# A two-layer attention and expert kernel on eight cores: head axis innermost, sums moved to TensorE, state matmuls in four pieces

## Chip, cores and metric

One Trainium2 chip (trn2), eight cores, one program on all of them. Each core has 16 of the 128 batches (512 tokens of 128 features), all in float32, and no core talks to another. The metric is the device time in microseconds of the slowest core.

## What is computed

Two layers, each attention and a mixture of experts, all with residuals:

```python
x = x + attn0(cond0(x, c))                  # 16 heads of 64, rotary, softmax over 32 steps
x = x + ffn0(cond0b(x, c))                  # 8 experts, top 2, and a shared one, hidden 256
x = x + attn1(cond1(x, c))
x = x + ffn1(cond1b(x, c))                  # 8 experts, top 2, hidden 256

# cond1: kx = modulated(x) as 16 heads of 8, each token by itself:
scores = einsum('bnhd,bnjd->bnhj', kx, kx) / sqrt(8); A = softmax(scores, -1)
out = modulated(einsum('bnhj,bnjd->bnhd', A, kx))
# attn1: 16 heads of 8, over the 32 steps of a batch:
h_kk = f * h_kk + beta * k k^T              # 8 x 8 per head, token
h_kv = f * h_kv + beta * k v^T
qs   = solve(h_kk + diag(lamb), q)          # 30 conjugate-gradient steps
o    = qs @ h_kv; og = rmsnorm(o * sigmoid(gate)); out = og @ Wo
```

## The kernel before

**Work.** Each engine has its own instruction stream, written out by hand, and runs it in order. Semaphore counters (`Steps`: a list of step names, `done(name)` is the value to wait for) tie the streams together. After attention of layer 0 the 512 tokens are two chunks of 256 (two tiles of 128 partitions each). There are four mixtures, layer 0 for chunks 0 and 1 and layer 1 for chunks 0 and 1, cut into 18, 18, 16 and 16 units; `units.to(n)` issues units up to n in a stream at this place. A unit is: two matmuls with 256 columns (L913, L914), a SiLU on ScalarE, a multiply on VectorE (L1663), two matmuls of 128 columns (L929), and every second unit a scaling on ScalarE and an addition on GpSimd (L1532). `BEFORE` and `BESIDE_S` say how many units go before which step; G0 is the first unit of layer 1. Hidden activations have a ring of three, so the up matmuls of unit u wait for the multiply of unit u - 3.

**Head attention (`k_` steps)**, once per chunk. Each token's 16 heads of 8 attend to one another. With heads in rows of 8 features, products over 9 of 16 head offsets are made on VectorE for tile 0 (`k_products`, L1811) and on GpSimd for tile 1 (L1552), summed over 8 features by reductions (L1817), and mirrored by ScalarE copies; maximum (L1827), subtraction, exponential, sum (L1838) follow; then products with the weights (L1848 on VectorE, L1559 on GpSimd, which also folds its half in two at L1564), reductions over offsets (`k_mix`, L1860) and a normalisation (L1866). PE transposes the result (`k_oT`), VectorE scales it (`k_xo`), PE multiplies by the output weights (`k_y`), VectorE scales (`k_y1`), and PE projects (`m_project`: L1049 and L947).

**States and solve (`m_` steps)**, once per chunk. VectorE writes the terms beta k k^T (48 upper cells of 64, `m_added`, L1925) and GpSimd, or VectorE (L1933), beta k v^T (64 cells) into `U_[token, tile, head, cell]`, so that a head's 112 cells are neighbours and the heads lie 112 apart. A scan (`m_span`, L1939) gives decay products, ScalarE spreads them to `blocks`. PE makes one matmul per head and tile (`m_states`, L1102), 128 x 128 weights by 112 columns, into all eight banks, and ScalarE copies them to `A` and `Hv` with heads innermost (`m_keep_k`, `m_keep_v`). On 8 x 9 systems for 32 (tile, head) pairs VectorE then does an elimination: per k a pivot (reciprocal, L1963), a column (L1969), products (L1992) and differences (L2006) row by row, while GpSimd does the last two rows (L1596, L1599). Back-substitution follows (L2024, L2033), tile by tile in turn. The outputs are products (L2039 for 5 of 8 rows, GpSimd L1606 for 3) and reductions (L2048). Then come gate (L2056), the square on ScalarE, a norm with a root by Newton steps (L1670 to L1686), and the normalised output (L2081).

**Order.** The elimination of chunk 0 is interleaved with head attention of chunk 1, that of chunk 1 with the output norm of chunk 0. After chunk 0's output is normalised, the `s_` steps (transpose, projection, t, z, router) make the input of its layer-1 mixture. The layer-1 input of chunk 0 also waited on PE for all states of chunk 1, which come before it in the queue:

```python
            m_forgets(1, 1)
            m_states(1, 0)
            m_states(1, 1)
            s_early(0)
            s_ogT(0)
            s_x3T(0)
```

The remaining units of layer 1 are spread over the solve of chunk 1 on VectorE from `G0 + 1` on, up to `G0 + 10` before its normalised output.

## Time and profile before

| | us |
|---|---|
| median of 3 runs | 339.96 (339.05 to 342.4) |
| the profiled execution | 339.71 |
| its span on core 4, the slowest | 338.1 |
| spans of the eight cores | 332.8 to 338.1 |
| PE busy | 227.2 |
| VectorE busy | 227.3 |
| ScalarE busy | 127.6 |
| GpSimd busy | 107.4 |

The span is from the first to the last instruction of a core; the profiled execution took 1.6 us more than it. Busy times of engines overlap. DVE is VectorE, ACT ScalarE, POOL GpSimd, PE TensorE. The granted clock is a share of full speed.

### The profile page before, as it was taken

To read this page: it belongs to the slowest core of one execution; us is meant where nothing else is said; L and a number is where in the kernel's file an instruction comes from. 1 tells how busy PE (TensorE), PEld (TensorE's weight loads), DVE (VectorE), ACT (ScalarE), POOL (GpSimd) and SP (SyncE) were. 2 spreads that over 40 slices of the span, in tenths; PEclk is the share of its full clock that TensorE was granted. 3 is DMA by queue.
4 is the path that set the end of the run, shared out by engine and by line. 5 is a ranking of instruction groups with operands and counts; after the bars stand their busy time and mean duration, and the time that the engine had idled before them with its cause. 6 is when DMAs were issued, how large, how long until landed. Compare 5 with 4: busy or idle time off the path is not lost.

```text
span 338.1 us, 5321 instructions; the slowest of 8 cores (332.8 to 338.1 us)
## 1 busy us (share of the span) xinstructions
PE 227.2 (67%) x1491; PEld 175.6 (52%) x1491; DVE 227.3 (67%) x499; ACT 127.6 (38%) x274; POOL 107.4 (32%) x107
## 2 busy tenths in 40 slices
PE   1559879988999876865953700280823777899894
PEld 1223546666789745753823700050811655688794
DVE  0118798895854437698389799999979768813431
ACT  1101343444744843631543550033432232236643
POOL 4013331323111123190239171374123604103123
PEclk9999979999999979599895965576785559599999
DMA  7999910000000003000000000000000000000000
GB/s 178 300 333 253 319 39 2 10 1 4 2 0 2 0 1 61 0 0 2 0 2 0 2 0 0 0 1 1 3 0 0 0 1 0 4 0 2 16 1 17
DMA packets 7673, 13.15 MB, mean 39 GB/s; under 512 B 4071, under 2 KB 6413, under 8 KB 6877
## 3 DMA queue, kind: packets, MB, share of 16 engines
q1 hardware_dynamic: 7645, 12.82, 12.9%
q8 instruction: 13, 0.21, 0.2%
q14 instruction: 15, 0.12, 0.1%
HBM read 12.31 MB, written 0.51 MB: 38 GB/s over the span
## 4 chain that ended last, share of the span: by engine, by line
PE 35%; DVE 32%; issue 19%; ACT 6%; POOL 4%; DMA 1%; DVEq 1%; POOLq 0%; ACTq 0%; SPq 0%
PE ps L913 7%; PE ps L914 6%; PE ps L929 6%; PE ps L230 5%; DVE shared L1848 3%; DVE shared L1925 3%; DVE shared L1992 3%; ACT L1252 2%; DVE shared L458 2%; DVE shared L452 2%; DVE p_hid L1663 2%; DVE shared L1811 2%; DVE shared L511 1%; ACT p_sil L1252 1%; DMA shared<-start 1%
## 5 line engine op out<-in xcount | busy, mean ns | idle before, releaser
L1663 DVE TENSOR_TENSOR p_hid<-p_sil,ps 128x256 f32<-128x256 f32 x68 | 27.8, 417 | 48.8 <-ACT p_sil L1252 48.7
L1252 ACT ACTIVATE p_sil<-ps 128x256 f32<-128x256 f32 x68 | 25.4, 384 | 48.5 <-PE ps L914 46.2
L929 PE MATMUL ps<-w_w,p_hid 128*128 128x128 f32 x144 | 24.1, 294 | 11.6 <-DVE p_hid L1663 10.4
L929 PEld LDWEIGHTS ps<-w_w,p_hid 128*128 128x128 f32 x144 | 22.0, 204 | 17.6 <-issue 16.0
L1102 PE MATMUL ps<-shared,w_w 128*128 128x112 f32 x128 | 18.2, 311 | 18.8 <-DVE shared L1933 9.6
L1102 PEld LDWEIGHTS ps<-shared,w_w 128*128 128x128 f32 x128 | 17.7, 226 | 19.9 <-issue 19.9
L1532 POOL TENSOR_TENSOR p_acc<-p_acc,p_scaled 128x256 f32<-128x256 f32 x16 | 12.6, 787 | 44.0 <-ACT p_scaled L1252 43.6
L230 PE MATMUL ps<-shared 128*128 128x512 f32 x48 | 25.3, 660 | 1.0 <-ACT shared L358 0.8
L929 PE MATMUL ps<-w_w_dn,p_hid 128*128 128x128 f32 x128 | 20.9, 289 | 5.4 <-DVE p_hid L1663 5.4
L929 PEld LDWEIGHTS ps<-w_w_dn,p_hid 128*128 128x128 f32 x128 | 19.6, 201 | 9.2 <-issue 7.6
L952 PE MATMUL ps<-w_ident,shared 128*128 128x128 f32 x12 | 3.2, 361 | 30.9 <-DVE shared L1866 24.7
L914 PE MATMUL ps<-p_yT,w_w 128*128 128x256 f32 x72 | 23.9, 417 | 0.0
L913 PE MATMUL ps<-p_yT,w_w 128*128 128x256 f32 x72 | 23.8, 415 | 0.0
L1532 POOL TENSOR_TENSOR p_res<-p_res,p_scaled 128x256 f32<-128x256 f32 x16 | 11.6, 726 | 37.8 <-ACT p_scaled L1252 37.6
L1252 ACT ACTIVATE p_scaled<-ps,p_cw 128x128 f32<-128x128 f32 x68 | 21.3, 370 | 3.3 <-PE ps L929 1.1
L913 PE MATMUL ps<-p_xnT,w_w_up 128*128 128x256 f32 x64 | 21.7, 424 | 0.0
L914 PE MATMUL ps<-p_xnT,w_w_up 128*128 128x256 f32 x64 | 21.2, 417 | 0.0
L1252 ACT ACTIVATE shared<-ps 128x256 f32<-128x256 f32 (+4 forms) x26 | 12.4, 518 | 20.4 <-PE ps L952 7.0
L1252 ACT ACT_TABLE_LOAD x13 | 16.7, 1283 | 6.1 <-PE ps L914 3.3
L952 PEld LDWEIGHTS ps<-w_ident,shared 128*128 128x128 f32 x12 | 1.5, 173 | 32.8 <-issue 32.8
L1252 ACT ACTIVATE w_w<-w_w,w_in_batch 128x512 f32<-128x512 f32 x16 | 10.2, 711 | 16.2 <-DVE w_w L1939 16.2
L914 PEld LDWEIGHTS ps<-p_yT,w_w 128*128 128x128 f32 x72 | 15.0, 208 | 2.4
(241 smaller groups left out, 536.8 us busy)
## 6 DMA issues: line engine op xcount, KB each, us to landing
w_w<-w SPq DMA_DIRECT2D x1, 2304.0 KB
w_w_up<-w_up SPq DMA_DIRECT2D x1, 2048.0 KB
shared<-w_qkv SPq DMA_DIRECT2D x1, 1536.0 KB, 8.9
late<-early_rows SPq DMA_DIRECT2D x1, 1183.0 KB, 12.2
w_w<-w SPq DMA_DIRECT2D x1, 1152.0 KB
w_w_dn<-w_dn SPq DMA_DIRECT2D x1, 1024.0 KB
shared<-w_out SPq DMA_DIRECT2D x1, 512.0 KB, 10.9
shared<-start SPq DMA_DIRECT2D x1, 353.0 KB, 4.2
```

What stands on the lines that cost most here:

```text
L230: last = nc.tensor.matmul(bank[:, j * 512:(j + 1) * 512], xnT[:, tile, :], w_qkv[:, part * INNER + j * 512:part * INNER + (j + 1) * 512], ...
L452: nc.vector.tensor_tensor(rc[:, i, :].rearrange("p (h f) -> p h f", f=HD), psum.rearrange("p (h f) -> p h f", f=HD), cos[:].unsqueeze(1).b ...
L913: nc.tensor.matmul(bank[:, 0:CH], wa, x_in, start=True, stop=True)
L914: nc.tensor.matmul(bank[:, CH:2 * CH], wb, x_in, start=True, stop=True).then_inc(up, 1)
L929: last = nc.tensor.matmul(tile_(DOWN_BANKS[u // 2 % 2], n), tile_(hid[:, u % RING, :], n), weights, start=(which == 0 and n == 0), stop=(w ...
L1102: last = nc.tensor.matmul(STATES[n][:, h, 0:KK + D1 * D1], blocks[:, n, h].rearrange("p b n -> p (b n)"), U_[:, n, h, :], start=True, stop ...
L1252: return nc.scalar.activation(out_, in_, func, **kw)
L1532: tt(total, before, scaled[:, at % 2, :], ALU.add).then_inc(acc, 1)
L1663: tt(hid[:, u % RING, :], sil[:, u % RING, :], UP_BANK[u % RING][:, CH:2 * CH], ALU.mult).then_inc(mul, 1)
L1848: tt(prod[:, (n * H1 + lo) * D:(n * H1 + hi) * D].rearrange("p (o h d) -> p o h d", h=H1, d=D1), sf[c][:, n, lo:hi, :].unsqueeze(3).broadc ...
L1925: last = tt(added, bk4[:, i, n, :].unsqueeze(2).broadcast_to(list(added.shape)), k4[:, j, n, :].unsqueeze(1).broadcast_to(list(added.shape ...
L1992: last = tt(products, A[c][:, k, i:, :], A[c][:, i, k:k + 1, :].broadcast_to([P, width, SYS]), ALU.mult)
```

## The change

**Heads innermost.** `kx`, `sf`, `U_` and the query of layer 1 have the head as the last axis, and some weights are permuted on the host to match. `U_` is `[token, tile, cell, head]` with 128 cells (full k k^T and k v^T), written by one VectorE instruction per tile (`m_added`), so that a head's cells lie 16 elements apart. States and solution systems are one array `VA` of 8 x 17 cells.

**Sums on TensorE.** The sum over 8 features is 8 accumulating matmuls with the identity per tile (`k_scores`), the sum over 16 offsets 16 matmuls per tile that also transpose (`k_oT`), the sum over 8 rows of the outputs 8 matmuls (`m_summed`). The probabilities are normalised ahead of the weighted product (`k_probs`) instead of the mixture behind it.

**GpSimd.** Its head attention products, U terms, query, elimination rows and output products go to VectorE. It keeps the additions of the experts, the forgets and one power.

**States in pieces.** `m_states` makes 8 heads of one tile at a time (four pieces per chunk) into two banks of PSUM each, in turn; ScalarE copies a piece in one instruction (`m_keep`).

**Elimination.** Products and differences take blocks of several rows, at most two blocks per k (`TOP_ROWS`); the back-substitution is done for both tiles at once. The `m_elimination` generator hands out single steps (32 in all).

**Order.** On PE, the output sum and the layer-1 input of chunk 0 are put between the state pieces of chunk 1; on VectorE the output of chunk 0 is normalised before the diagonal of chunk 1, and ten units of chunk 0's layer-1 mixture are interleaved in the solve of chunk 1.

```diff
+TOP_ROWS = 3, 2, 1, 4, 3, 2, 1
...
+        def k_scores(c, n):
+
+            pe.wait_ge(*k_dve[c].done(f"prod{n}"))
+            if n:
+                pe.wait_ge(*k_act[c].done("x2T"))
+            bank, size = SCORE_BANKS[n], OFF * H1
+            for d in range(D1):
+                at = (n * D1 + d) * size
+                last = nc.tensor.matmul(bank, ident[:], prod[:, at:at + size], start=(d == 0), stop=(d == D1 - 1))
+            last.then_inc(k_pe[c](f"sc{n}"), 1)
...
         def k_oT(c):
+            pe.wait_ge(*k_act[c].done("sf1"))
+            for n in tiles:
+                pe.wait_ge(*k_dve[c].done(f"ap{n}0"))
+                for o in range(H1):
+                    if o == H1 // 2:
+                        pe.wait_ge(*k_dve[c].done(f"ap{n}1"))
+                    last = nc.tensor.matmul(tile_(M_BANK[0], n), prod[:, (n * H1 + o) * D:(n * H1 + o + 1) * D], ident[:],
+                                            start=(o == 0), stop=(o == H1 - 1))
+            last.then_inc(k_pe[c]("oT"), 1)
...
+            for h in range(HALF_HEADS):
+                last = nc.tensor.matmul(state[:, h, :], blocks[:, n, first + h].rearrange("p b n -> p (b n)"), U_[:, n, :, first + h],
+                                        start=True, stop=True)
+            last.then_inc(m_pe[c](f"st{piece}"), 1)
+
+        def m_summed(c):
+
+            if c == 0:
+                pe.wait_ge(*m_act[-1].done("q"))
             else:
+                pe.wait_ge(*s_act[c - 1].done("res"))
+            for i in range(D1):
+                if i in (0, D1 // 2):
+                    pe.wait_ge(*m_dve[c].done(f"op{2 * i // D1}"))
+                terms = Hv[c][:, i].rearrange("p j (n h) -> p n j h", n=NC)
+                last = nc.tensor.matmul(SUM_BANK, ident[:], terms, start=(i == 0), stop=(i == D1 - 1))
+            last.then_inc(m_pe[c]("osum"), 1)
...
             m_states(0, 0)
             m_states(0, 1)
+            k_scores(1, 0)
+            m_states(0, 2)
+            k_scores(1, 1)
+            m_states(0, 3)
             k_oT(1)
             k_y(1)
             m_project(1)
...
             m_forgets(1, 1)
+            s_early(0)
+            m_summed(0)
             m_states(1, 0)
+            s_ogT(0)
             m_states(1, 1)
-            s_early(0)
-            s_ogT(0)
             s_x3T(0)
             s_t(0)
+            m_states(1, 2)
             s_z(0)
+            m_states(1, 3)
             s_znT(0)
             s_r1(0)
+            units.to(SUMMED + 1)
+            m_summed(1)
...
+            for part, (rows_, many, width, products) in enumerate(rows_below(c, k)):
+                tt(products, A[c][:, k, rows_.start:, :].unsqueeze(1).broadcast_to([P, many, width, SYS]),
+                   A[c][:, rows_, k, :].unsqueeze(2).broadcast_to([P, many, width, SYS]), ALU.mult).then_inc(S(f"p{k}{part}"), 1)
...
+            m_outputs(0, 0)
+            m_outputs(0, 1)
             m_added(1, 0)
...
+            m_gate(0)
             m_span(1, 1)
...
+            s_norm(0)
+            s_norm_mean(0)
+            s_norm_guess(0)
+            s_norm_step(0, "w0")
             m_added(1, 1)
...
+            for step in ROOT_STEPS[1:]:
+                s_norm_step(0, step)
+            s_normalize(0)
+            m_query(1)
+
+            second = m_elimination(1)
             m_diagonal(1)
```

## Rows read from the trace of the kernel before

**Rows 1.** Five stretches: busy us (instructions) per engine, granted PE clock, DMA share, GB/s

```profile
126.00:172.00 46.00, 33.72 (x168) 26.47 (x168) 32.44 (x50) 20.05 (x58) 17.70 (x14) 0.89 0.07 12
172.00:205.00 33.00, 11.77 (x76) 10.20 (x74) 30.18 (x32) 14.74 (x26) 16.62 (x7) 0.72 0.00 1
205.00:252.00 47.00, 18.08 (x94) 14.34 (x94) 43.41 (x109) 10.33 (x22) 17.24 (x17) 0.68 0.00 1
252.00:298.00 46.00, 30.39 (x128) 23.38 (x128) 36.26 (x125) 14.28 (x32) 14.24 (x17) 0.63 0.00 1
298.00:338.00 40.00, 34.47 (x221) 30.37 (x220) 11.48 (x34) 20.33 (x58) 10.16 (x14) 0.99 0.03 8
```

Their columns after the stretch's length are PE, PEld, DVE, ACT and POOL.

**Rows 2.** Timeline of VectorE: start us, us, line, operation, output and input, count

```profile
176.97 5.92 DVE L1925 TENSOR_TENSOR shared<-shared 128x512 f32<-128x512 f32 x2
...
190.14 0.59 DVE L1827 TENSOR_REDUCE shared<-shared 128x16 f32<-128x256 f32 x1
...
228.39 0.35 DVE L1963 RECIPROCAL late<-late 128x32 f32<-128x32 f32 x1
...
251.17 0.43 DVE L2056 SCALAR_TENSOR_TENSOR shared<-shared 128x256 f32<-128x256 f32 x1 [0.17 <-DVE shared L2048]
251.51 0.61 DVE L1951 TENSOR_TENSOR shared<-shared,p_lam 128x256 f32<-128x256 f32 x1
...
282.17 1.49 DVE L2039 TENSOR_TENSOR shared<-shared 128x1280 f32<-128x1280 f32 x1 [0.17 <-DVE shared L2033]
...
297.06 0.42 DVE L2081 TENSOR_TENSOR shared<-shared 128x256 f32<-128x256 f32 x1
```

**Rows 3.** VectorE groups by shape, 120 to 300: busy us, mean ns, idle before them

```profile
L1860 DVE TENSOR_REDUCE shared<-shared 128x64 f32<-128x1024 f32 x4 | 7.5, 1882 | 0.1
...
L1817 DVE TENSOR_REDUCE shared<-shared 128x144 f32<-128x1152 f32 x4 | 5.3, 1339 | 0.1
...
L2048 DVE TENSOR_REDUCE shared<-late 128x128 f32<-128x1024 f32 x2 | 3.7, 1876 | 1.8 <-POOL late L1606 1.8
```

**Rows 4.** Timelines of VectorE and of GpSimd, head attention of chunk 0

```profile
130.50 3.14 DVE L1811 TENSOR_TENSOR shared<-shared 128x1152 f32<-128x1152 f32 x1
...
145.15 2.32 DVE L1848 TENSOR_TENSOR shared<-shared 128x1024 f32<-128x1024 f32 x1
...
147.73 2.77 DVE L1848 TENSOR_TENSOR shared<-shared 128x1024 f32<-128x1024 f32 x1
...
129.86 2.57 POOL L1552 TENSOR_TENSOR shared<-shared 128x1152 f32<-128x1152 f32 x1 [6.56 <-ACT shared L1252]
...
143.09 3.31 POOL L1559 TENSOR_TENSOR shared<-shared 128x1792 f32<-128x1792 f32 x1 [1.25 <-ACT shared L1252]
```

**Rows 5.** Timeline of VectorE, two dependent instructions in the second elimination

```profile
271.37 0.23 DVE L1992 TENSOR_TENSOR shared<-shared 128x64 f32<-128x64 f32 x1
271.70 0.23 DVE L2006 TENSOR_TENSOR shared<-shared 128x64 f32<-128x64 f32 x1
```

**Rows 6.** PE: two stretches as in rows 1, four timeline rows, one group

```profile
137.00:142.00 5.00, 5.00 (x16) 4.37 (x17) 2.56 (x7) 2.55 (x7) 0.73 (x1) 0.50 0.00 0
142.00:156.00 14.00, 9.61 (x52) 7.30 (x52) 12.62 (x14) 6.24 (x17) 9.30 (x5) 0.99 0.00 0
...
137.95 1.06 PE L913 MATMUL ps<-p_yT,w_w 128*128 128x256 f32 x2
...
142.70 0.60 PE L913 MATMUL ps<-p_yT,w_w 128*128 128x256 f32 x2
...
165.08 0.53 PE L1049 MATMUL ps<-w_wfb,shared 128*128 128x32 f32 x4
...
183.36 5.37 PE L1102 MATMUL ps<-shared,w_w 128*128 128x112 f32 x32 [8.28 <-DVE shared L1925]
...
L1102 PE MATMUL ps<-shared,w_w 128*128 128x112 f32 x128 | 18.2, 311 | 18.8 <-DVE shared L1933 9.6 <-DVE shared L1925 9.2
```

**Rows 7.** ScalarE group by shape, 120 to 300

```profile
L1252 ACT ACTIVATE late<-ps 128x512 f32<-128x512 f32 x2 | 1.2, 588 | 0.0
```

More of the change, by code:

```diff
@@ L794, in mixing_phase @@
-    m_act = steps("m_act", "fbt sqk sqq k q v gT gate db0 db1 hk0 hk1 hv0 hv1")
-    ELIM = ("ri0 col0 " + " ".join(f"p{k} t{k} d{k} ri{k + 1} a{k} col{k + 1}" for k in range(LOW - 2))
-            + f" t{LOW - 2} a{LOW - 2} ri{LOW - 1} col{LOW - 1} ri{LOW} col{LOW} t{LOW} a{LOW} ri{D1 - 1}")
-    BACK = " ".join(f"{what}{k}{n}" for k in range(D1 - 1, 0, -1) for what in ("bt", "bx") for n in tiles)
+    k_pe = steps("k_pe", "x2T kx sc0 sc1 oT y")
+    k_dve = steps("k_dve", "xk kx0 kx prod0 prod1 max sub sum rsum probs ap00 ap01 ap10 ap11 xo y1")
@@ L1995, in m_products @@
[L1995 to L2011 removed]
+            if k:
+                dve.wait_ge(*S.done(f"d{k - 1}1" if k + TOP_ROWS[k - 1] < D1 else f"d{k - 1}0"))
+            else:
+                dve.wait_ge(*S.done("q"))
@@ new lines, in m_step, with m_elimination @@
+        def m_step(c, k):
+            m_products(c, k)
+            yield
+            m_differences(c, k)
+            yield
+            m_pivot(c, k + 1)
+            yield
+            if k + 1 + TOP_ROWS[k] < D1:
+                m_differences(c, k, 1)
+                yield
+            if k + 2 < D1:
+                m_column(c, k + 1)
+                yield
+        def m_elimination(c):
+            m_pivot(c, 0)
+            yield
+            m_column(c, 0)
+            yield
+            for k in range(D1 - 1):
+                yield from m_step(c, k)
@@ L2255, in then @@
+            for n in tiles:
+                for which in range(2):
+                    next(first)
+                    next(first)
+                    k_weighted(1, n, which)
+            for _ in range(7):
+                next(first)
+            k_xo(1)
+            for _ in range(5):
+                next(first)
+            k_y1(1)
+            for _ in range(5):
+                next(first)
             m_gates(1)
-            m_products(0, 4)
-            m_differences(0, 4)
+            next(first)
@@ L2360, in then @@
-            s_weights(0, "kept")
-            units.to(G0 + 2)
-            m_back(1, 3)
-            s_weights(0, "sum")
-            m_out_of_above(1, 3)
-            s_weights(0, "over")
-            m_back(1, 2)
-            s_weights(0, "weights")
-            m_out_of_above(1, 2)
-            units.to(G0 + 3)
-            m_back(1, 1)
-            m_out_of_above(1, 1)
-            m_outputs(1)
-            units.to(G0 + 4)
-            m_summed(1, 0)
-            units.to(G0 + 5)
-            m_summed(1, 1)
+            for _ in range(7):
+                next(second)
@@ new lines, in then @@
+            s_logits(0)
+            next(second)
+            units.to(G0 + 1)
+            next(second)
+            s_weights(0, "differences")
+            next(second)
+            s_weights(0, "compared")
+            next(second)
+            units.to(G0 + 2)
+            s_weights(0, "ranks")
+            next(second)
+            s_weights(0, "kept")
+            next(second)
+            s_weights(0, "sum")
+            units.to(G0 + 3)
+            next(second)
+            s_weights(0, "over")
@@ new lines, in then @@
+            next(second)
+            s_weights(0, "weights")
+            ahead_of = G0 + 3
+            for at, _ in enumerate(second):
+                if at % 3 == 2:
+                    ahead_of += 1
+                    units.to(ahead_of)
+            m_rhs(1)
+            for k in range(D1 - 1, 0, -1):
+                m_back(1, k)
+                m_out_of_above(1, k)
+                if k % 3 == 1:
+                    ahead_of += 1
+                    units.to(ahead_of)
+            m_outputs(1, 0)
```

625 lines of the change are left out of this document (210 added, 415 removed).

## The prediction

> **What bounds the kernel now.** I read the stages first: busy time of each engine in five stretches [rows 1]. Before 126 us nothing is edited. From 126 to 298 VectorE (DVE) is busy 142 of 172 us, and in 172 to 252 it has 73.6 of 80, TensorE (PE) 30. In the last 40 us PE has 34.5, VectorE 11.5. So VectorE's in-order queue sets the middle, the expert units on PE the end. Next, VectorE's order of time gives milestones [rows 2]: first term of U of chunk 0 at 176.97, first maximum of chunk 1 at 190.14, last pivot of chunk 0 at 228.39, gate of chunk 0 at 251.17, diagonal of chunk 1 at 251.51, its output products at 282.17, its normalised output at 297.06 (ends 297.48). Then the rates, and what GpSimd (POOL) does to them.
>
> **Rates.** VectorE over contiguous runs takes 0.15 us + 1.05 ns an element: 256 elements 0.42, 1280 in 1.49 [rows 2]. Waiting for nothing, it starts 0.08 us before its predecessor ends (251.51 against 251.60 [rows 2]); behind its direct predecessor's result, 0.10 after [rows 5]. Reductions with a long stride are dear: 1024 elements 1.88; over neighbours, 1152 in 1.34 [rows 3].
>
> The product at 130.50 took 3.14, ending 1.2 us after GpSimd's instruction ended at 132.43; that at 145.15 ended 1.1 after GpSimd's at 146.40 [rows 4]. The formula gives 1.36 and 1.22 alone: VectorE stood still meanwhile. The Trainium skill (SBUF — State Buffer, Who interferes with whom) says that a DVE instruction with two SBUF inputs and a GpSimd instruction that reads SBUF exclude each other. By that rule, the trace agrees, deleting GpSimd's work hands its time back to VectorE.
>
> A float32 matmul is two records here: 128 records of the state line [rows 6] for its 64 matmuls. Two records of 256 columns took 1.06 us where the granted clock was 0.50 (1.2 GHz) and 0.60 where it was 0.99 (2.4 GHz) [rows 6]; less what the pipeline overlaps, a 256-column matmul costs 0.85 or 0.43, a 128-column one 0.43 or 0.22. So a state piece (8 of 128 columns) is 3.4 or 1.8, a score sum (8 of 144) 3.8 or 2.0. After an idle stretch PE starts at the low level: 32 records of 112 columns took 5.37 us after 8.28 idle [rows 6], against 3.0 at the high rate.
>
> **Part by part**, against the span of 338.1.
>
> (a) Head attention of chunk 0, to the projection at 165.08 [rows 6]. VectorE loses product 3.14, weighted products 2.32 + 2.77 [rows 4] and 0.4, sums 2 x 1.34, mixing 2 x 1.88 [rows 3] and 2 x 1.1 (576 elements at that rate), normalise 0.42: 17.7. It gains products 2 x 1.36, weighted ones 4 x 1.22, probabilities 0.69: 8.3. So 9.4 less on VectorE. But PE gains 16 score matmuls of 144 columns (3.9 us at 2.4 GHz) and 32 of 128 columns (7.0) that add the weighted products and stand in its queue as one block before the units. PE was busy 33.7 of 46 us here [rows 1]. Step by step: scores end near 137, maximum 140, weighted products 146.5 to 152, PE reaches the block when the multiply of unit 28 is done, 150.6 to 152.8, and leaves it at 157.8 to 160; then two units instead of one and the projection: 163 to 166. Change 0 (-2 to +2).
>
> (b) To the maximum of chunk 1. U's terms cost VectorE 5.92 [rows 2] and, unblocked, some 1.5; now one contiguous product of 2048 per tile, 2.3 each. Products, sums and query: some 5 against 2.7 + 0.4. VectorE is through at 185.5. Now the maximum waits for PE: from 179.3 pieces 0 (3.4, low level) and 1 (2.0), score sum (2.0), piece 2 (1.8), score sum (2.0), 190.7, and ScalarE's (ACT's) copies: 191.2. Change +1 (-1.6 to +3).
>
> (c) To the gate of chunk 0, 61.0 before. VectorE, start to start: rest of head attention 9.0; elimination: ten products and ten differences of 4608 elements each, 11.1, columns 1.4, pivots 2.2, diagonal 0.5, thus 15.2 with all gaps filled, 19.7 with none; 17.5 here, between other instructions. Back-substitution and right-hand side 3.2, norms of chunk 1 1.7, keys 0.7, scan 1.1, output products 2.3, waits (state copy, exponential, projections, GpSimd's forgets) 3.5: 39.0. Then the output sum: 8 matmuls of 256 columns, from the low level; 4.4 remain behind the last product, and U (2.2) hides in them. 43.4 against 61.0. Gone are the mixing reductions, strided U (two stretches), GpSimd's rows with their blocking, its outputs for which VectorE waited 1.8, and two reductions of 1.88 [rows 3]. Change -17.6.
>
> (d) Gate of chunk 0 to diagonal of chunk 1, 0.3 before. Here the change gives back. The normalisation of chunk 0, formerly spread in the second elimination, runs first: scan 1.1, norm sum and steps, U 2.2: 7.4. Meanwhile PE stands: behind state piece 0 its queue holds the transpose of that output, then piece 1, projection, t, piece 2, z, piece 3. VectorE's next instruction is the diagonal, which needs ScalarE's copy of piece 3, and the whole elimination is queued behind it. After the idle stretch, by the rates above and at 2.4 GHz from piece 1's end on: transpose and copy 0.8, piece 1 3.4, projection 1.1 and copy 0.6, t and residual 1.2, piece 2 1.9, z 1.0, piece 3 1.9, copy 1.2 (1024 elements, by the 512-element copy's 0.59 [rows 7]): 13.1. So 20.5 against 0.3: +20.2.
>
> (e) To its output products, 30.7 before: elimination 19.7 with open gaps, right-hand side and back-substitution 6.0, router and ten expert multiplies of chunk 0 4.8: 30.5, less 1 for gaps they fill, plus 1 for units not ready. Before stood norm steps and waits on GpSimd. The units now start in the solve, near 267 instead of 274, but the later part can't use it, see (g). Change -0.2.
>
> (f) To the normalised output, 15.3 before: products 2.5, last four sums 1.9, gate and square 1.0, norm sum 0.7, nine chained steps at 0.19 + 0.10 2.6, a unit's multiply 0.3, product 0.4: 9.4. -5.9.
>
> (g) Then 40.6 us. The places in the queues of chunk 0's last units and all units of chunk 1 are unedited: 0, plus 1 if PE enters it at the low level.
>
> Sum: 0 + 1 - 17.6 + 20.2 - 0.2 - 5.9 + 1 = -1.5, so 336.6. The profiled execution took 1.6 more than its span, and lies 0.25 under the median: 338.4, and with half a microsecond for PE's new wait chains **339 us**, no change.
>
> **Rivals.** (1) PE mostly at 2.4 GHz: (a) -2, (b) -2.6 from my value, output sum -1, chain in (d) -3: -8.6, **330**, 20%. For: (a) keeps PE busier. Against: in 252 to 298 it had 0.63 of full clock [rows 1].
>
> (2) Gaps fill better: both eliminations near 15.2 + 2: -4, **335**, 8%. For: chunk 0 had one instruction between nearly all. Against: back-substitution of chunk 1 is now one bare chain, each step 0.10 apart.
>
> (3) Slower, by PE: low level in the block of (a) (+2), in (b) (+2) and through the chain of (d) with units pacing the solve (+4): **347**, 15%. It decides from about 4 us on.
>
> (4) Slower, by the read of U. State matmuls streamed 112 neighbours, now 128 elements lying 16 apart. No row shows PE reading so. The ends are the rate of neighbours and, by VectorE's strided sums (1.7 ns an element against 1.05 [rows 2, 3]), up to twice; I take the first, as PE streams a column a record in 0.85 ns at best. At twice, each piece costs 1.9 more, three on the way to (b)'s end and three in (d): +11, **350**, 17%. The Trainium skill (Advanced Engine Details and Errata, SBUF Cachelines) names a penalty where each access falls in another 16-byte line; this speaks against the change, and no row here shows it for PE.
>
> **Chances.** Forecast 40%. Within 1% is about what measurement can tell from no change: 336.6 to 343.4. Faster: (1), (2) and the lower part of the forecast's own 334 to 343: 0.39. Same 0.26. Slower: (3), (4) and a rest: 0.35. Range 328 to 350: (1) with less than all of (2), to (4). The forecast's own range is 334 to 343.
>
> **What would show it.** VectorE products of 1152 near 1.36, of 2048 near 2.3. Projection of chunk 0 at 163 to 166, behind a PE block of 7 us. VectorE idle some 5 us ahead of the maximum of chunk 1. Gate of chunk 0 near 235. VectorE idle 9 to 13 us before the second diagonal, near 255, released by the last state copy; then 30 us to the outputs, 9 to the normalised output, 40 to the end. Wrong if state pieces at 2.4 GHz take over 2 us, if PE sits at the high level through (d), if the block in (a) hides beside VectorE, or if the contiguous products cost over 1.05 ns an element.

## The result and the profile after

The changed kernel is **slower**: 355.67 us (354.07 to 355.71, 4 runs) against 341.18 for the kernel before, ratio 1.043 (95% interval 1.035 to 1.051). Run again on another chip it gave 355.43 against 339.07, ratio 1.049 (1.045 to 1.052). The forecast was 339, no change, with a range of 328 to 350: the measured time lies above it.

The page of the changed kernel, first the busy times, then the granted clock in 40 slices, then the two lines on the chain that ended last:

```profile
PE 264.4 (75%) x1711; PEld 214.0 (61%) x1711; DVE 200.0 (57%) x428; ACT 124.5 (35%) x264; POOL 56.5 (16%) x70
...
PEclk9999989999999999899969859688795687869998
...
PE 46%; DVE 25%; issue 16%; ACT 7%; POOL 2%; DVEq 1%; DMA 1%; ACTq 0%; POOLq 0%; SPq 0%
PE ps L1112 7%; PE ps L923 5%; PE ps L907 5%; PE ps L908 5%; PE ps L230 4%; PE ps L1126 3%; PE ps L1032 2%; PE ps L1042 2%; ACT L1289 2%; DVE shared L458 2%; DVE shared L452 2%; DVE shared L1934 2%; DVE p_hid L1629 2%; DVE shared L511 1%; ACT p_sil L1289 1%
```

VectorE works 27 us less (227.3 before), TensorE 37 more (227.2), and TensorE has nearly half of the chain. Its heaviest line there is L1112, the state matmuls. The milestones of [rows 2], now (timeline of VectorE: start us, us, ...):

```profile
194.42 1.05 DVE L1791 TENSOR_REDUCE shared<-shared 128x32 f32<-128x512 f32 x1 [9.79 <-ACT shared L1289]
...
198.18 0.43 DVE L1900 TENSOR_TENSOR late<-late,p_lam 128x256 f32<-128x256 f32 x1 [1.92 <-ACT late L1289]
...
240.12 0.42 DVE L1996 SCALAR_TENSOR_TENSOR shared<-shared,ps 128x256 f32<-128x256 f32 x1 [2.15 <-PE ps L1126]
...
264.03 0.42 DVE L1900 TENSOR_TENSOR shared<-shared,p_lam 128x256 f32<-128x256 f32 x1 [16.21 <-ACT shared L1289]
...
277.19 0.42 DVE L1629 TENSOR_TENSOR p_hid<-p_sil,ps 128x256 f32<-128x256 f32 x1 [2.20 <-ACT p_sil L1289]
...
296.68 2.35 DVE L1989 TENSOR_TENSOR shared<-shared 128x1024 f32<-128x1024 f32 x2
304.17 0.42 DVE L1996 SCALAR_TENSOR_TENSOR shared<-shared,ps 128x256 f32<-128x256 f32 x1 [5.14 <-PE ps L1126]
...
309.52 0.42 DVE L2022 TENSOR_TENSOR shared<-shared 128x256 f32<-128x256 f32 x1
```

Read the brackets: VectorE idles 9.79 us ahead of the maximum of chunk 1, 16.21 ahead of the second diagonal, and 5.14 ahead of the gate of chunk 1, for the sum of the outputs. The same milestones as stages, in us (each the difference of two starts; the normalised output by its end; the span is 352.2):

| stage | before | forecast | after |
|---|---|---|---|
| (a) start to projection of chunk 0 | 165.1 | 165.1 | 164.4 |
| (b) to maximum of chunk 1 | 25.1 | 26.1 | 30.0 |
| (c) to gate of chunk 0 | 61.0 | 43.4 | 45.7 |
| (d) to diagonal of chunk 1 | 0.3 | 20.5 | 23.9 |
| (e) to output products of chunk 1 | 30.7 | 30.5 | 32.65 |
| (f) to normalised output of chunk 1 | 15.3 | 9.4 | 13.3 |
| (g) to the end | 40.6 | 41.6 | 42.3 |
| sum | 338.1 | 336.6 | 352.2 |

So (c) gains 15.3 us, (d) gives back 23.6, and (b) loses 5. The profiled run, 354.07 us, was the fastest of the four; its span is 15.6 us above the forecast sum. TensorE's rows of (b) and (d) show what the pieces cost:

```profile
178.69 7.31 PE L1112 MATMUL ps<-shared,w_w 128*128 128x128 f32 x32 [4.43 <-DVE shared L1873]
185.82 2.14 PE L1032 MATMUL ps<-shared,w_ident 128*128 128x144 f32 x16
187.80 3.65 PE L1112 MATMUL ps<-shared,w_w 128*128 128x128 f32 x16
...
247.63 0.66 PE L946 MATMUL ps<-w_ident,shared 128*128 128x128 f32 x2 [4.19 <-DVE shared L2022]
248.08 3.67 PE L1112 MATMUL ps<-shared,w_w 128*128 128x128 f32 x16
...
254.41 3.65 PE L1112 MATMUL ps<-shared,w_w 128*128 128x128 f32 x16
257.99 0.71 PE L941 MATMUL ps<-w_vmat,shared 30*128 30x128 f32 x4
258.54 0.60 PE L1170 MATMUL ps<-w_vmat,shared 30*128 30x128 f32 x4
259.07 3.73 PE L1112 MATMUL ps<-shared,w_w 128*128 128x128 f32 x16
```

and the clock of some of these stretches (length, then PE, PEld, DVE, ACT, POOL busy, granted clock):

```profile
248.10:251.60 3.50, 3.50 (x18) 3.49 (x18) 0.00 (x0) 0.38 (x1) 0.00 (x0) 0.52 0.00 0
254.40:258.00 3.60, 3.60 (x19) 3.11 (x17) 0.00 (x0) 0.00 (x0) 0.00 (x0) 1.00 0.02 5
...
298.00:301.00 3.00, 2.95 (x7) 2.44 (x8) 1.04 (x1) 0.00 (x0) 0.00 (x0) 0.50 0.00 0
```

A piece takes 3.65 us at clock 1.00 (2.4 GHz) and 3.67 at 0.52 (mostly 1.2 GHz). The forecast had 1.8 and 3.4.

### The profile page after: what moved, and what is told of

Read it like the earlier page. It is cut to its first block, busy times and chain, and to the rows that moved or that the text cites. A ratio compares the mean times of both kernels' runs of the same rounds, so it can differ in the third digit from the quotient of the medians.

```text
span 352.2 us, 5556 instructions; the slowest of 8 cores (350.8 to 352.2 us)
## 1 busy us (share of the span) xinstructions
PE 264.4 (75%) x1711; PEld 214.0 (61%) x1711; DVE 200.0 (57%) x428; ACT 124.5 (35%) x264; POOL 56.5 (16%) x70
## 4 chain that ended last, share of the span: by engine, by line
PE 46%; DVE 25%; issue 16%; ACT 7%; POOL 2%; DVEq 1%; DMA 1%; ACTq 0%; POOLq 0%; SPq 0%
PE ps L1112 7%; PE ps L923 5%; PE ps L907 5%; PE ps L908 5%; PE ps L230 4%; PE ps L1126 3%; PE ps L1032 2%; PE ps L1042 2%; ACT L1289 2%; DVE shared L458 2%; DVE shared L452 2%; DVE shared L1934 2%; DVE p_hid L1629 2%; DVE shared L511 1%; ACT p_sil L1289 1%
## 5 line engine op out<-in xcount | busy, mean ns | idle before, releaser
L1629 DVE TENSOR_TENSOR p_hid<-p_sil,ps 128x256 f32<-128x256 f32 x68 | 27.7, 417 | 53.0 <-ACT p_sil L1289 52.6
L1112 PE MATMUL ps<-shared,w_w 128*128 128x128 f32 x128 | 29.3, 397 | 4.4 <-DVE shared L1873 4.4
L1112 PEld LDWEIGHTS ps<-shared,w_w 128*128 128x128 f32 x128 | 26.5, 235 | 5.7 <-issue 4.6
L923 PE MATMUL ps<-w_w,p_hid 128*128 128x128 f32 x144 | 23.2, 286 | 7.8 <-DVE p_hid L1629 7.8
L1042 PE MATMUL ps<-w_ident,shared 128*128 128x128 f32 x128 | 16.6, 295 | 10.3 <-DVE shared L1812 10.3
L1042 PEld LDWEIGHTS ps<-w_ident,shared 128*128 128x128 f32 x128 | 16.2, 210 | 10.9 <-issue 10.9
L907 PE MATMUL ps<-p_yT,w_w 128*128 128x256 f32 x72 | 22.4, 393 | 0.0
L908 PE MATMUL ps<-p_yT,w_w 128*128 128x256 f32 x72 | 21.9, 386 | 0.0
L1566 POOL TENSOR_TENSOR p_acc<-p_acc,p_scaled 128x256 f32<-128x256 f32 x16 | 12.5, 779 | 50.1 <-ACT p_scaled L1289 49.8
L230 PEld LDWEIGHTS ps<-shared 128*128 128x128 f32 x48 | 9.2, 210 | 10.6 <-issue 10.3
L908 PEld LDWEIGHTS ps<-p_xnT,w_w_up 128*128 128x128 f32 x64 | 13.8, 215 | 2.4
```

The source lines that it names most:

```text
L230: last = nc.tensor.matmul(bank[:, j * 512:(j + 1) * 512], xnT[:, tile, :], w_qkv[:, part * INNER + j * 512:part * INNER + (j + 1) * 512], ...
L907: nc.tensor.matmul(bank[:, 0:CH], wa, x_in, start=True, stop=True)
L908: nc.tensor.matmul(bank[:, CH:2 * CH], wb, x_in, start=True, stop=True).then_inc(up, 1)
L923: last = nc.tensor.matmul(tile_(DOWN_BANKS[u // 2 % 2], n), tile_(hid[:, u % RING, :], n), weights, start=(which == 0 and n == 0), stop=(w ...
L1042: last = nc.tensor.matmul(tile_(M_BANK[0], n), prod[:, (n * H1 + o) * D:(n * H1 + o + 1) * D], ident[:], start=(o == 0), stop=(o == H1 - 1))
L1112: last = nc.tensor.matmul(state[:, h, :], blocks[:, n, first + h].rearrange("p b n -> p (b n)"), U_[:, n, :, first + h], start=True, stop= ...
```

## The experiments

All are compared with the kernel before on their own chip. In the profiles of the variants of the changed kernel the slowest core reached the projection of chunk 0 at 165.3 to 167.3 us, in the first profile of the changed kernel at 164.4, though nothing ahead of it differs in these edits; so I compare from the projection of chunk 0 to the end of the span ("rest"), which is 187.8 us in both profiles of the changed kernel. The repeat of it:

> The changed kernel itself, once more and on the same chip as the three others: ratio to the kernel before 1.043 within 0.8%, and the stages within 0.5 us of those already read: 30.0 us from the projection of chunk 0 to the maximum of chunk 1, 45.7 to the gate of chunk 0, 23.9 to the second diagonal, 32.7 to the output products, 13.3 to the normalised output, 42 to the end.

Measured on the slowest core: stages (b) to (g) 30.01, 45.68, 23.91, 32.67, 13.25, 42.26, within 0.03 us of the first. Over the 16 cores of these two executions (b), (d) and (e) vary by less than 0.2 us and (c) lies at 45.6 to 45.9 (once 47.3). But (f) lies between 12.4 and 13.6, and (g) in two groups, 40.9 to 41.1 and 41.9 to 42.3: in its first 6 us the granted clock was 0.75 on core 0 and 0.50 on core 5 of the first profile. So up to 1.3 us in (g) can lie between two cores of one kernel. In the variants single cores differ elsewhere too, by up to 0.5 us in (b) (E12), 1.3 in (e) (E2) and 1.7 in (d) (one core of E5). The differences that carry the argument below are larger, or hold on all eight cores; the rest of the median core is within 0.7 us of the slowest core's in every row of the table.

The rest leaves (a) out, and there the changed kernel is not quite the kernel before: over eight cores (a) took 161.6 to 165.1 us before (median 163.5), and 163.5 to 164.8 (164.1) and 163.5 to 166.4 (164.5) in the two profiles of the changed kernel.

| kernel | ratio (95%) | (b) | (c) | (d) | (e) | (f) | (g) | rest |
|---|---|---|---|---|---|---|---|---|
| changed, second run | 1.049 (1.045-1.052) | 30.0 | 45.7 | 23.9 | 32.7 | 13.3 | 42.3 | 187.8 |
| E1 reads neighbours | 1.026 (1.023-1.030) | 27.3 | 44.9 | 20.5 | 32.8 | 13.6 | 41.1 | 180.2 |
| E2 pieces first | 1.025 (1.021-1.029) | 30.0 | 45.7 | 15.0 | 32.8 | 12.5 | 42.0 | 178.0 |
| E3 U by head | 1.032 (1.028-1.036) | 27.7 | 44.2 | 21.3 | 32.6 | 13.1 | 42.1 | 181.0 |
| E5 both | 1.007 (1.004-1.009) | 27.7 | 44.2 | 13.6 | 32.6 | 13.6 | 41.1 | 172.7 |
| E6 sum by halves | 1.040 (1.037-1.043) | 30.0 | 45.7 | 23.9 | 32.7 | 11.0 | 41.8 | 185.0 |
| E7 kept busy | 1.041 (1.039-1.043) | 30.0 | 45.8 | 23.9 | 32.7 | 11.0 | 41.7 | 185.1 |
| E14 unit later | 1.042 (1.039-1.044) | 30.0 | 45.8 | 23.9 | 30.8 | 12.5 | 41.9 | 184.8 |
| E16 U in pairs | 1.025 (1.022-1.028) | 27.0 | 44.3 | 20.5 | 32.6 | 13.8 | 41.4 | 179.5 |
| E8 = E5, E6, order of U | 0.989 (0.987-0.991) | 27.7 | 44.2 | 9.5 | 32.8 | 11.0 | 42.2 | 167.3 |
| E9 = E8, scores early | 0.985 (0.983-0.988) | 24.1 | 47.5 | 9.5 | 32.8 | 10.9 | 41.1 | 165.9 |
| E12 = E9, kept busy | 0.981 (0.978-0.985) | 24.1 | 47.4 | 9.5 | 32.8 | 11.0 | 39.7 | 164.4 |
| E15 = E12, unit later | 0.982 (0.979-0.985) | 24.1 | 47.4 | 9.5 | 31.3 | 11.0 | 41.7 | 165.0 |
| E17 = E15 with pairs | 0.981 (0.979-0.983) | 23.4 | 47.8 | 9.5 | 31.3 | 11.0 | 41.8 | 164.8 |
| E18 = E17, 17 for 24 | 0.978 (0.976-0.980) | 23.4 | 47.8 | 9.5 | 31.3 | 11.0 | 39.7 | 162.6 |

The kernel before has a rest of 173.0.

**E1, the read alone.**

```diff
-                last = nc.tensor.matmul(state[:, h, :], blocks[...], U_[:, n, :, first + h],
+                last = nc.tensor.matmul(state[:, h, :], blocks[...], U_[:, n].rearrange("p a h -> p (a h)")[:, (first + h) * ADDED:(first + h + 1) * ADDED],
```

> The changed kernel, in which each state matmul reads 128 neighbouring elements of U where the change reads 128 that lie 16 apart; the same number of columns and matmuls, nothing else touched. It puts wrong terms into the states, so only its time means anything. Theory S (the stride): of the six state pieces on the path, those at the 2.4 GHz clock fall from 3.65 us to about 1.8 to 1.9, those at 1.2 GHz stay at 3.4 to 3.65. The maximum of chunk 1 then comes near 191 instead of 194.4, the wait ahead of the second diagonal falls from 16.2 to about 12.5 us, and the span falls by 7 us, from 352.2 to about 345. Rival R (the price lies in the weights or in the write of 128 columns for each head, not in the read): the pieces keep 3.65 us and the span stays at 352 within 1.5.

```profile
179.60 6.28 PE L1112 MATMUL ps<-shared,w_w 128*128 128x128 f32 x32 [4.43 <-DVE shared L1873]
...
187.68 1.95 PE L1112 MATMUL ps<-shared,w_w 128*128 128x128 f32 x16
...
245.41 3.62 PE L1112 MATMUL ps<-shared,w_w 128*128 128x128 f32 x16
...
251.68 1.95 PE L1112 MATMUL ps<-shared,w_w 128*128 128x128 f32 x16
...
257.92 0.43 DVE L1900 TENSOR_TENSOR shared<-shared,p_lam 128x256 f32<-128x256 f32 x1 [12.78 <-ACT shared L1289]
```

Theory S holds: 1.95 at 2.4 GHz, 3.62 after the idle stretch at 1.2 GHz, rest 7.6 us shorter. Of these, 7.0 are in (b), (c) and (d), 2.7, 0.8 and 3.4; the maximum came 2.7 us earlier where 3.4 were expected. The other 1.1 are in (g), less 0.5 lost in (e) and (f), and can be the clock alone. The stride costs nothing at the low clock, where a contiguous piece is as slow. R falls.

**E10, the step.** `step = {(0, 2): 2, (0, 3): 4, (1, 2): 8, (1, 3): 3}.get((c, piece), 16)` and `terms[:, :, h % step]` as moving operand.

> The changed kernel in which four of the eight state pieces read 128 elements of U that lie 2, 4, 8 and 3 elements apart (8, 16, 32 and 12 bytes: pieces 2 and 3 of chunk 0, pieces 2 and 3 of chunk 1, all of which run at the 2.4 GHz clock); the others keep 16. It puts wrong terms into the states, so only its durations mean anything. Theory G (the price goes with each 16 bytes that an element does not share with its neighbour): step 4 and 8 cost what step 16 does, 3.65 us, step 2 nearly half way or nothing, 1.95 to 2.8, step 3 between. Rival H (any step that is not one is dear): all four 3.65. Rival J (the price goes by 64 bytes): only step 16 is dear, 8 gives about 2.8, 4 and below 1.95.

Pieces in steps of 2, 4, 8 and 3, all at clock 1.00:

```profile
190.47 1.98 PE L1114 MATMUL ps<-shared,w_w 128*128 128x128 f32 x16
...
194.25 3.79 PE L1114 MATMUL ps<-shared,w_w 128*128 128x128 f32 x16
...
256.31 3.89 PE L1114 MATMUL ps<-shared,w_w 128*128 128x128 f32 x16
...
261.22 2.99 PE L1114 MATMUL ps<-shared,w_w 128*128 128x128 f32 x16
```

Two elements in 16 bytes cost nothing, one costs double, step 3 lies between: theory G. The Trainium skill (Advanced Engine Details and Errata, SBUF Cachelines) says that a 16-byte line needs at least two hits to be read at full rate; by that rule, the trace agrees at 2.4 GHz, now for TensorE's moving operand. At 1.2 GHz the runs show no such price (3.67 us at step 16, 3.62 for neighbours in E1).

**E4, the same read in the kernel before.** Its 112 elements taken 16 apart.

> The kernel before the change, in which each state matmul reads 112 elements of U that lie 16 apart in place of 112 neighbours, and nothing else. It puts wrong terms into the states, so only its time means anything. Theory S: a record at 2.4 GHz goes from 0.12 to 0.20 us; the 64 records of chunk 1, 8.99 us from 237.85 on, take 12.8 and end near 250.7, with their last copy near 251.7, just where the second diagonal stands (251.5). So the reads cost 4 us on the tensor engine and 0 to 1.5 us at the end: ratio 1.000 to 1.005. Rival: the 7 us that the same step cost in the changed kernel also show here, ratio 1.02; then something else than the two places where the change made the vector engine wait for pieces would be at work.

The 64 records of chunk 1, in the kernel before and here:

```profile
237.85 8.99 PE L1102 MATMUL ps<-shared,w_w 128*128 128x112 f32 x64 [9.62 <-DVE shared L1933]
...
235.69 12.93 PE L1102 MATMUL ps<-shared,w_w 128*128 128x112 f32 x64 [9.63 <-DVE shared L1933]
```

The time ratio is 1.001 (0.999 to 1.002): 4 us more of TensorE are free here, where VectorE has other work. In the changed kernel it waits for the pieces.

**E3 and E16, two layouts that keep the whole computation.** E3: `U_ = arena([P, NC, H1, ADDED])`, read as `U_[:, n, first + h, :]`. E16: `U_ = arena([P, NC, H1 // 2, ADDED, 2])`, read as `U_[:, n, (first + h) // 2, :, (first + h) % 2]`.

> The changed kernel with U stored head by head, so that each state matmul reads 128 neighbours, and the four products that fill U write with a step of 128 elements between heads. The whole computation is kept. Theory S: state pieces at 2.4 GHz near 1.9 us, as in the kernel that reads neighbours. The vector engine's four products are rated from the rows of strided reads at up to 1.7 ns an element, 3.6 us instead of 2.28; two of them lie in front of the maximum of chunk 1 where that engine idles 9.8 us, one is hidden by the output sum except some 1 us, one lies in front of the normalised output of chunk 0 and costs 1.3. So the span is 352.2 - 7 + 2.3, near 347.5. Rival W (a step in the write is free): each product stays at 2.3 us, span near 345. Rival R: the pieces keep 3.65 us and the span is 352 to 355.

> The changed kernel with U stored so that two heads lie side by side: a state matmul reads 128 elements that lie 2 apart (8 bytes), the vector engine writes runs of two. The whole computation is kept. By the run on steps, a read at step 2 costs the tensor engine nothing (1.98 us a piece). Theory V (the vector engine's write, too, is free as long as neighbours share 16 bytes): the four products fall back from the 3.7 us of the layout by head to 2.3, the stages are those of the kernel that read neighbours, 27.3, 44.9 and 20.5 us, and the span comes near 345. Rival X (a write by any step is dear): 3 to 3.7 us a product, span near 347.

The groups of the product by shape (busy us, mean ns), first E3's, then E16's:

```profile
L1873 DVE TENSOR_TENSOR shared<-shared 128x2048 f32<-128x2048 f32 x4 | 14.8, 3705 | 0.1
```

```profile
L1874 DVE TENSOR_TENSOR shared<-shared 128x2048 f32<-128x2048 f32 x4 | 9.1, 2286 | 0.1
```

Head by head, the price moves from TensorE to VectorE's write, 3.7 us a product for 2.28. In pairs both are free (a piece takes 1.98): V holds, X falls, and the rest, 179.5, is as short as E1's.

**E2 and E5, the order.** In both queues the four pieces of chunk 1 stand first:

```diff
-            m_states(1, 0)
-            s_ogT(0)
-            m_states(1, 1)
-            s_x3T(0)
...
+            for piece in range(PIECES):
+                m_states(1, piece)
+            s_ogT(0)
+            s_x3T(0)
```

> The changed kernel, in which the four state pieces of chunk 1 and their four copies stand ahead of the transpose, the projection and the rest of the chain of chunk 0, on the tensor engine and on the scalar engine. Theory Q (queue order): the pieces run from 239.8 on, 3.65 us each, the last ends near 254.5 and its copy near 255.5, so the second diagonal comes at about 255.5 instead of 264.0 and the span falls by 7 to 8.5 us, to about 344. Rival P (another input is late): if the copies' banks or the second tile's U hold the pieces, or if the chain of chunk 0 behind them then delays the units of layer 1 that share the second solve, less than 4 us arrive at the end and the span stays above 348.

> The changed kernel with U stored head by head and with the four state pieces and their copies of chunk 1 ahead of the chain of chunk 0. Theories S and Q together: in the first part 3.5 us are gained by the faster pieces; in chunk 1 pieces 0 and 1 are through by 244, pieces 2 and 3 wait for the copies that free their banks, the last ends near 250 and is copied by 251, so the second diagonal comes 13 us earlier than in the changed kernel, less 1 to 2 us for the dearer products: span 352.2 - 3.5 - 13 + 2, about 338, which is the span of the kernel before. If only one theory holds: 344 to 348. If the units of layer 1 then set the pace of the second solve (rival P), above 342.

E2, the pieces, and the diagonal behind them:

```profile
242.66 14.12 PE L1112 MATMUL ps<-shared,w_w 128*128 128x128 f32 x64
...
258.00 0.42 DVE L1896 TENSOR_TENSOR shared<-shared,p_lam 128x256 f32<-128x256 f32 x1 [7.31 <-ACT shared L1287]
```

Stage (d) is 8.9 us shorter, rest 9.8: theory Q. E5 has both, rest 172.7 for 173.0 of the kernel before. So stride (7.6) and order (9.8) together are more than the 14.8 us by which the rest grew. E3's 6.8 and E2's 9.8 are 16.6, and E5 has 15.1 of them; the 1.5 between can be a wait counted in both, or the clock in (f) and (g). In whole time E5 is still 0.7% above the kernel before, some 2.3 us. Its slowest core reached the projection at 166.7 us against 165.1, which the rest leaves out, so stride and order do not account for all of the slowdown.

**E6 and E7, the sum of the outputs of chunk 1.** E6 adds halves on VectorE (`tt(top, top, below, ALU.add)` for 4, 2 and 1 rows) in place of `m_summed(1)`. E7 puts 12 matmuls of 256 columns into the idle stretch ahead of the sum.

> The changed kernel, in which the output sum of chunk 1 is undone on the tensor engine and made on the vector engine, by three additions of halves (1024, 512 and 256 elements, 2.4 us by 0.15 us + 1.05 ns an element, 2.6 with the steps between dependent ones). Chunk 0 keeps its sum on the tensor engine. Theory O: in the changed kernel the gate of chunk 1 comes 5.1 us after the last product, because the tensor engine adds 16 records that start after 5.35 us of idling, at half clock. With the additions it comes 2.7 after: the normalised output 2.4 to 2.5 us earlier, and the span falls by as much, to near 349.8 (ratio to the kernel before 0.7% lower than the changed kernel's, near 1.036). Rival T: the tensor engine, now idle for 5 us longer ahead of the last stage, runs more of that at half clock and gives 1 to 2 us back: span 351 to 352.

> The changed kernel with twelve added float32 matmuls of 256 columns (24 records) on the tensor engine where it waits for the outputs of chunk 1; they write the bank that the output sum then overwrites, and change no result. At 2.4 GHz they take 5.2 us, which is the length of the wait (5.35 us). Theory K (the clock after an idle stretch costs what the prediction put into PE's chains): the sum's 16 records then take 3.6 to 4.4 us instead of 5.95, the granted clock of that stretch is near 1.0 instead of 0.6, the normalised output comes 1.5 to 2.3 earlier and the span falls by 1.5 to 3 us, to 349 to 350.7. Rival L: the added matmuls themselves start slow and end after the outputs are ready, so that the sum starts later by up to 2 us: span 352 to 354.

The sum in the changed kernel, then the added matmuls and the sum in E7:

```profile
298.05 5.95 PE L1126 MATMUL ps<-shared,w_ident 128*128 128x256 f32 x16 [5.35 <-DVE shared L1989]
```

```profile
294.21 5.34 PE L1264 MATMUL ps<-p_x2T,w_ident 128*128 128x256 f32 x24
299.73 3.69 PE L1126 MATMUL ps<-shared,w_ident 128*128 128x256 f32 x16 [0.17 <-DVE shared L1993]
```

and its clock there:

```profile
299.70:303.40 3.70, 3.67 (x17) 3.29 (x18) 1.01 (x1) 0.00 (x0) 0.00 (x0) 1.00 0.02 4
```

Each takes 2.3 us out of (f); that (g) is 0.5 shorter too is less than its cores differ by. By the ratio E6 is 0.8% below the changed kernel, where 0.7% was expected. Theories O and K hold: 2.3 us were the price of the clock, and VectorE's additions (2.44 us for 1792 elements) avoid it.

**E14, the first unit of layer 1.** `units.to(G0 + 1)` is deleted, so that its multiply is issued with the next.

> The changed kernel, in which the vector engine's multiply of the first expert unit of layer 1 stands behind two more steps of the second elimination and two steps of the router (it goes directly ahead of the second unit's). In the changed kernel the vector engine idled 2.2 us before it, until the scalar engine had loaded a table (1.28 us) and made the silu. Theory E: that wait is the greater part of the 2.15 us by which the stage from the second diagonal to the output products was longer than forecast; the stage falls from 32.7 to 30.7 to 31.5 us, the span by 1.2 to 2. Rival F: the units are paced by the tensor engine at half clock there, the wait only moves to the next multiply, and the stage keeps 32.3 or more.

Stage (e) falls to 30.76, by 1.9 us: theory E. VectorE had stood behind a silu that was not ready, and the longest such wait is now 0.6. Stage (f) falls by 0.7 as well, as the output sum there takes 5.22 us in place of 5.95.

**E8, E9, E12, E15, E17, E18, put together.** E8 adds E6 and this order of the second product for U to E5, E9 moves the score sums of chunk 1 ahead of three of the four pieces, E12 keeps TensorE busy ahead of the last stage:

```diff
             m_added(1, 0)
-            m_gate(0)
             m_span(1, 1)
+            m_gate(0)
+            m_added(1, 1)
...
             m_states(0, 0)
-            m_states(0, 1)
             k_scores(1, 0)
-            m_states(0, 2)
             k_scores(1, 1)
+            m_states(0, 1)
+            m_states(0, 2)
             m_states(0, 3)
...
             s_early(1)
+            for _ in range(WARM):
+                nc.tensor.matmul(S_BANK[0], ident[:], x2T[1], start=True, stop=True)
             s_ogT(1)
```

> U by head and state pieces of chunk 1 first, as in the kernel with both, and three steps more: the output sum of chunk 1 by additions of halves on the vector engine, the second product for U of chunk 1 right behind the gate of chunk 0 and no longer inside its norm, and the second scan ahead of that gate. In the kernel with both, pieces 2 and 3 started after 3.5 us of waiting for that product and the second diagonal after 4.5 us of idling of the vector engine. Theory Q: that idling goes to 1 us or less, 3.5 gained; the additions bring 2.4: span 339.4 - 5.9, about 333.5, time near 335.5, ratio to the kernel before about 0.99. Rival P: the chain of chunk 0 behind the pieces, not the second diagonal, now holds the second solve, and only the 2.4 of the additions arrive: span 337, ratio 1.0.

> The kernel with the additions of halves, and one more change of order in the first layer's chunk 1: its score products stand ahead of the second product for U on the vector engine, its two score sums directly behind the first state piece on the tensor engine, their copies and the exponential ahead of state copies on the scalar engine, and the exponential's sum ahead of the first diagonal. Theory B: the maximum of chunk 1 waited for the tensor engine's queue (score sums behind pieces 1 and 2); it comes 3.5 us earlier, near 191, the first diagonal stays near 196.5, and the vector engine does 2 to 3 us of the attention's steps in its idle time: span 2 to 3 us below that of the kernel with the additions. Rival D: the wait only moves from the maximum to the diagonal and the steps moved there stood in gaps of the elimination anyway: 0 to 1 us.

> The kernel with the score sums early, and 24 added float32 matmuls of 256 columns on the tensor engine in the 11.5 us in which it waits for the normalised output of chunk 1; they write the bank that the transpose of that output then overwrites. They take 10.3 us at 2.4 GHz. Theory K: the stage from the normalised output to the end, whose first 6 us ran at half clock, starts at the high level, and 2 to 3 us are gained: span near 330.3, ratio to the kernel before near 0.978. Rival L: these 6 us are a chain of short matmuls and copies in which the clock matters little, or the added matmuls end late: 0 to 1 us gained.

> The kernel with the score sums early and with the tensor engine kept busy ahead of the last stage, and the first expert unit's multiply of layer 1 two steps later, as in the run on that alone. Theory E: 1.2 to 2 us less than without it, a ratio to the kernel before near 0.977. Rival F: 0 to 0.5 us less, ratio 0.981.

> All the steps that helped, and U in pairs of heads in place of head by head. Theories V and E: the product ahead of the first state piece and the one ahead of the norm of chunk 0 lie on the path, 1.4 us each, and part of the one in front of the maximum; so 2.5 to 3 us less than the kernel that differs from it only in the layout: ratio to the kernel before near 0.969. Rival X: no difference from that kernel.

> The kernel with all the steps and U in pairs, and 17 added matmuls in place of 24 ahead of the last stage. With the unit's multiply two steps later, the 24 began at half clock and took 13.1 to 13.3 us instead of 10.6, so that they ended 2 us after the normalised output of chunk 1, and gave back what the multiply had brought. Theory M: 17 take 10.2 at most, end before that output, and the last stage falls from 41.8 us to 39.7 to 40: 1.8 to 2.1 us less than with 24, a ratio to the kernel before near 0.975. Rival N: the last stage is longer for another reason and keeps 41 or more; ratio 0.981.

E8 as theory Q said: (d) 9.5, rest 167.3. E9: the maximum comes 3.55 us earlier, but (b) and (c) together are only 0.3 shorter, which is rival D. VectorE now waits 2.14 us for the exponential, which ScalarE makes behind the copies of two pieces and a table load of 1.28. The other 1.1 us of E9's gain lie in (g), which took 41.0 on three of E8's eight cores already. E12: (g) is 1.4 shorter, between K and L, and so on all cores (39.6 to 39.7 for 41.1 to 41.3). Matmuls and copies alternate in its first 6 us, so probably only part of the doubled rate counts. E15 brought nothing over E12: (e) 1.5 less, (g) 2.0 more. The added matmuls in E15 and the transpose behind them; the added matmuls on core 0 of the same execution; then both in E18, on its slowest core and on core 3:

```profile
279.67 13.08 PE L1263 MATMUL ps<-p_x2T,w_ident 128*128 128x256 f32 x48
292.59 0.38 PE L946 MATMUL ps<-w_ident,shared 128*128 128x128 f32 x2
...
276.43 10.63 PE L1263 MATMUL ps<-p_x2T,w_ident 128*128 128x256 f32 x48
```

```profile
279.40 10.30 PE L1263 MATMUL ps<-p_x2T,w_ident 128*128 128x256 f32 x34
290.40 0.41 PE L946 MATMUL ps<-w_ident,shared 128*128 128x128 f32 x2 [0.70 <-DVE shared L2038]
...
275.95 7.61 PE L1263 MATMUL ps<-p_x2T,w_ident 128*128 128x256 f32 x34
287.58 0.41 PE L946 MATMUL ps<-w_ident,shared 128*128 128x128 f32 x2 [4.02 <-DVE shared L2038]
```

They started at half clock in E15 (granted clock 0.50 in their first 2.3 us; 10.63 us for the same 24 in E12), so that the transpose started 2.4 us after the normalised output (290.17). Two of the eight cores of that execution, 0 and 6, started them at clock 1.00; there they took 10.63 us and (g) 39.6, against 41.7 to 41.8 on the other six. With 17, (g) is 39.6 to 39.7 on seven cores of E18 (theory M), and the rest of the slowest is 162.6. On core 3, where the 17 started at the high level, they ended 4.0 us before the transpose, TensorE was back at half clock 2 us behind it (256 columns in 1.06 us), and (g) took 41.0. So added matmuls can be too many and too few.

E17 missed: with pairs a product is 1.4 us cheaper, but the rest falls by 0.2. The gate of chunk 0 now waits 2.1 us for TensorE's sum (0.48 in E15), whose 16 records take 6.25 us for 5.94, and the second diagonal waits 2.9 (1.42) for ScalarE's copies: what the products save has become waiting. E18 is the fastest, 332.24 us, 2.2% under the kernel before, where 2.5% were expected.

## Why the prediction was wrong, point by point

The step that failed is the price of a state piece at 2.4 GHz, "1.8" to "2.0" us in (b) and (d): it measured 3.65, as the stride of 16 elements nearly doubles the time of TensorE's read (E1, E10). This is 7.0 of the 15.6 us by which the span missed. The next largest is the clock of the output sum in (f), 2.3 (E6, E7). The greatest cost of the change, the wait in (d), was forecast by its mechanism and nearly by its size.

- **What bounds it and the rates.** VectorE's products came as forecast: 1.35 for 1152 elements, 2.28 for 2048, 1.22 for 1024. What GpSimd still does seems to hold VectorE up as before: two norm steps beside it take 0.79 and 0.90, each ending 0.1 us after a GpSimd instruction, and the next takes 0.23.

```profile
170.17 0.79 DVE L1646 TENSOR_TENSOR shared<-shared 128x64 f32<-128x64 f32 x1
171.07 0.90 DVE L1648 SCALAR_TENSOR_TENSOR shared<-shared 128x64 f32<-128x64 f32 x1
172.07 0.23 DVE L1650 SCALAR_TENSOR_TENSOR shared<-shared 128x64 f32<-128x64 f32 x1
...
169.29 1.59 POOL L1566 TENSOR_TENSOR p_acc<-p_acc,p_scaled 128x256 f32<-128x256 f32 x2 [1.95 <-ACT p_scaled L1289]
170.84 1.04 POOL L1588 TENSOR_TENSOR shared<-shared,w_own_later 128x512 f32<-128x512 f32 x1
```

- **(a) right in mechanism, low in size.** Projection at 164.4 (163 to 166), behind a block of 7.31 us for which VectorE idles 6.42. In the second profile the slowest core reached it at 166.4, and the median core came 0.6 and 1.0 us later than before, where the step said 0 (-2 to +2).
- **(b) wrong by 3.9.** The mechanism was right (VectorE waits for TensorE's pieces and sums). The mis-sized term is "piece 2 (1.8)" and the rest of the pieces: 3.65. E1 takes 2.7 us off. Of the other 1.2, 0.7 is the first two pieces, 6.1 us start to start in E1 for 5.4, and 0.5 the copies behind the last score sum.
- **(c) wrong by 2.3.** The output sum came as forecast, 4.35 us behind the last product for 4.4. Ahead of it, start to start, the elimination took 18.6 for 17.5, right-hand side and back-substitution 4.4 for 3.2, the norms 2.3 for 1.7, and all waits together 2.7 for 3.5. The longest of these, 1.92, is the first diagonal's for the copy of piece 3. In E1 it is 0.23, though a slower output sum (6.04 for 5.17) hides half of that gain.
- **(d) mechanism right, size off by 3.4.** I wrote "Here the change gives back" and 20.2; it gave back 23.6. The term is pieces 2 and 3 at "1.9" each; piece 1 at the low level came as forecast (3.67 for 3.4). E1 removes 3.44, which is the whole miss.
- **(e) wrong by 2.15.** "Plus 1 for units not ready" was 2.2 in one wait, and E14 takes 1.9 off. The other 1 us of the miss is router and multiplies, 5.3 for 4.8, and right-hand side and back-substitution, 6.4 for 6.0, start to start.
- **(f) wrong by 3.9.** The step let four of eight sum matmuls hide and the last four take 1.9, thus at 2.4 GHz. But TensorE had idled for 5.35 us, as in [rows 6]; (c) had been given the low level, (f) not. E7 and E6 put 2.3 us on it. Of the other 1.6, 1.0 is the sum at clock 1.00: in E7 the gate still waits 2.88 us behind the last product, for 1.9. Gate and square took 1.3 for 1.0, and the first root step 0.67 for 0.19, beside a GpSimd addition that ended 0.04 us before it; these were not tested.
- **(g) right** within 0.7 on the slowest core, and within 0.7 on every other.
- **The rivals.** (4) was the one that came, in the place and by the mechanism given; it was given 17% and 11 us, and cost 7.0 in (b), (c) and (d) of the changed kernel: part of the first two pieces and one more in (b), 0.8 in (c), two in (d), while a piece at half clock costs nothing by it. The choice between its ends failed. I took the neighbours' rate since "PE streams a column a record in 0.85 ns at best", though the row nearest in kind was VectorE's strided one, at 1.7 to 1.05. (3) came in part, in (f) instead of (a), (b) and (d). (1) and (2) did not. The range ended where (4) alone ended; the errors of (c), (e) and (f) came on top, all of one sign.

Open: why the sum of chunk 0 takes 5.2 to 6.3 us from one kernel to the next, beyond that the clock rises at different moments in it. Why (a) ends up to 2 us later on one core than on another of the same kernel, and what of the slowdown lies there. Whether the block of 7 us in (a) pays was not tried.

## What to carry over

Before work moves to TensorE, look at how its moving operand lies: float32 elements four or more apart nearly halved the rate at 2.4 GHz, three apart cost half as much again, and two heads side by side avoided it for reader and writer alike. A matmul group placed behind another chain in an in-order queue costs its whole chain where the next engine has nothing else to do. The same strided read was free in one kernel and cost 7.0 us in the other. Price a group that follows an idle stretch at half clock. Size added matmuls so that they end before the real work even at half clock, and not long before it at full clock. And read more than one core: stages that depend on the clock differed by up to 1.3 us between cores of one execution.

## What the runs showed of the hardware

- TensorE's read by step, for 8 float32 matmuls of 128 columns at 2.4 GHz: 1.95 us at step 1, 1.98 at 2, 2.99 at 3, 3.79 at 4, 3.89 at 8, 3.65 at 16. At 1.2 GHz 3.62 (step 1) and 3.67 (step 16). One element per 16 bytes thus costs some 3.6 ns a column at either clock (3.65 us / 1024).
- VectorE's write of 2048 elements: 2.28 us contiguous or in runs of two, 3.70 with 512 bytes between neighbours.
